# Second-layer queries and keys as stacked 64-row operands, scored by two products in different halves of the array

**Profile.** One profiled execution on the slowest core, in us unless ns is written; L12 is line 12 of the kernel. 1 busy time (PEld: TensorE's weight loads), 2 busy tenths in 40 slices (PEclk: granted clock), 3 DMA queues, 4 the chain that ended last, 5 costly groups with the idle time before them and its releaser, 6 DMA issues.

```text
span 1681.4 us, 43596 instructions
## 1 busy us (share of the span) xinstructions
PE 1539.8 (92%) x16777; PEld 1147.6 (68%) x16777; DVE 1344.3 (80%) x2547; ACT 1216.3 (72%) x1697; POOL 1249.7 (74%) x1039
## 2 busy tenths in 40 slices
PE   4889999999999999999999999999999999999865
PEld 2557777776777767777677777777767777677654
DVE  2578888888888888888888888888888888888853
ACT  2477777777777777777777777777777777777643
POOL 5997877877788777778777778778777887777500
PEclk9999999999999999999999999999999999999986
DMA  2699999999999999999999999999999999999954
GB/s 58 114 170 197 185 185 203 196 193 191 194 187 187 202 189 189 199 191 193 190 196 194 191 194 184 190 203 194 194 187 195 187 190 202 190 177 190 183 111 93
DMA packets 1081117, 305.20 MB, mean 182 GB/s; under 512 B 1067952, under 2 KB 1068624, under 8 KB 1080912
## 3 DMA queue, kind: packets, MB, share of 16 engines
q1 hardware_dynamic: 1079760, 302.41, 101.7%
q10 hardware_dynamic: 1152, 0.00, 0.0%
HBM read 17.13 MB, written 16.78 MB: 20 GB/s over the span
## 4 chain that ended last, share of the span: by engine, by line
PE 43%; ACT 26%; DVE 16%; issue 12%; POOL 2%; DMA 1%; ACTq 0%; POOLq 0%; DVEq 0%; SPq 0%
DVE nmax L493 9%; ACT scores L403 9%; ACT prob L398 8%; PE mixed L698 7%; PE mixed L700 7%; PE mixed L699 7%; PE scores L659 4%; PE scores L684 4%; PE bank_w L766 4%; ACT k_odd L432 3%; PE scores L661 3%; PE scores L660 3%; PE bank_t L719 3%; ACT v_head L450 2%; PE bank_w L756 2%
## 5 line engine op out<-in xcount | busy, mean ns | idle before, releaser
L698 PE MATMUL mixed<-v_head,pt 128*128 128x129 f16 x4096 | 724.8, 224 | 2.5 <-DMA pt<-rows 2.5
L700 PE MATMUL mixed<-v_head,pt 128*128 128x129 f16 x4096 | 724.5, 221 | 0.0
L699 PE MATMUL mixed<-v_tail,pt 128*128 128x128 f16 x4096 | 724.3, 220 | 0.0
L493 DVE TENSOR_REDUCE nmax<-scores 128x1 f32<-128x1024 f32 x512 | 602.9, 1217 | 64.7 <-PE scores L684 45.2
L306 POOL TENSOR_TENSOR rows<-prob,rows 128x1024 f16<-128x1024 f32 x256 | 545.0, 2129 | 21.4
L403 ACT ACTIVATE scores<-scores,nmax 128x1024 f32<-128x1024 f32 x256 | 278.6, 1088 | 343.1 <-DVE nmax L493 343.1
L301 POOL TENSOR_SCALAR rows<-prob 128x1024 f16<-128x1024 f32 x256 | 267.1, 1043 | 269.0 <-ACT prob L398 265.4
L507 DVE SCALAR_TENSOR_TENSOR rows<-scores,rows 128x1024 f16<-128x1024 f32 x256 | 313.5, 1225 | 153.0 <-ACT rows L410 153.0
L699 PEld LDWEIGHTS mixed<-v_tail,pt 128*128 128x128 f16 x4096 | 408.0, 100 | 2.9 <-issue 0.3
L698 PEld LDWEIGHTS mixed<-v_head,pt 128*128 128x128 f16 x4096 | 400.7, 98 | 5.0 <-DMA pt<-rows 3.9
L700 PEld LDWEIGHTS mixed<-v_head,pt 128*128 128x128 f16 x4096 | 398.8, 97 | 0.0
(11 more groups left out here) (93 smaller groups left out, 1922.8 us busy)
## 6 DMA issues: line engine op xcount, KB each, us to landing
x_raw<-in_x_dram SPq DMA_DIRECT2D x32, 512.0 KB, 4.7
out_dram<-y SPq DMA_DIRECT2D x64, 256.0 KB, 2.9
pt<-rows SPq DMA_TRANSPOSE x512, 4.7
w_qkv<-in_L_conv_qkv_w_dram SPq DMA_DIRECT2D x3, 64.0 KB, 3.9
w_proj<-in_L_conv_proj_w_dram SPq DMA_DIRECT2D x1, 64.0 KB, 3.8
w_v<-in_L_conv_Wv_dram SPq DMA_DIRECT2D x1, 64.0 KB, 3.6
b_qk<-in_L_conv_bk_dram SPq DMA_DIRECT2D x4, 0.1 KB, 2.2
b_qk<-in_L_conv_bq_dram SPq DMA_DIRECT2D x2, 0.1 KB, 3.0
```

Source lines behind the costliest of these rows:

```text
L493: nc.vector.reduce_max(nmax[layer][:, t:t + 1], scores[layer][:, :], AX.X, negate=True).then_inc(maxed[layer], 1)
L698: mm(mixed[l][:, 0:C + 1], head, vh[:, im.p, m, 0:C + 1], start=(m == 0), stop=False)
L699: mm(mixed[l][:, 0:C], head, vt[:, im.p, m, :], start=False, stop=False)
L700: done = mm(mixed[l][:, 0:C + 1], tail, vh[:, im.p, m, 0:C + 1], start=False, stop=(m == TILES - 1))
```

**Old kernel.**

| | before |
|---|---|
| median of three runs (lowest to highest) | 1681.65 us (1681.08 to 1683.28) |
| the profiled execution's own time | 1683.15 us |
| its span | 1681.4 us |
| busy: TensorE, VectorE, ScalarE, GpSimd | 1539.8, 1344.3, 1216.3, 1249.7 us |
| shares of the chain of waits: TensorE, ScalarE, VectorE, issue | 43%, 26%, 16%, 12% |
| layer 1's score products (L684) | 512, mean 382 ns |
| granted TensorE clock, mean of the span | 0.985 of full speed |

**Task.**

```python
# layer 0: group norm, attention with 128 channels, projection, residual
x = _L0_conv_ref(x, ...)
# layer 1, CQK = 16
q = jnp.einsum('bchw,dc->bdhw', x, Wq) + bq[None, :, None, None]
k = jnp.einsum('bchw,dc->bdhw', x, Wk) + bk[None, :, None, None]
v = jnp.einsum('bchw,dc->bdhw', x, Wv) + bv[None, :, None, None]
attn = jax.nn.softmax(jnp.einsum('bdi,bdj->bij', q, k), axis=-1)
out = jnp.einsum('bcj,bij->bci', v, attn)
return gamma[0] * out + x
```

**Change tried.** The projection of each half now fills all 128 rows: for the first half of the positions rows 0 to 63 are the keys four times and rows 64 to 127 the queries four times, for the second half the other way round. One ScalarE operation writes the masked head of all rows, one VectorE operation subtracts it from all rows. As a query tile has to meet the keys of both halves, ScalarE copies each half's queries to the other 64 partitions, one slot later. A tile's two score products contract 64 rows each, one over partitions 0 to 63 and one over 64 to 127. The setup gets more small loads, copies and masks (29 loads for 19). Cut to its core:

```diff
-        qk1 = sb("qk1", [C, 2, 2, N], F16)
-        k_odd = sb("k_odd", [C, HALF], F16)
+        qk1 = sb("qk1", [C, 2, 3, HALF], F16)
+        qk1_masked = sb("qk1_masked", [C, HALF], F16)
...
-            def qk1_head_out(im, h):
-                cols = slice(h * HALF, (h + 1) * HALF)
+            def qk1_mask_out(im, h):
                 act.wait_ge(qk1_made, im.n * 2 + h + 1)
-                nc.scalar.activation(qk1[0:32, im.p, Q_SIDE, cols], bank_w[0:32, :], ACT.Identity,
-                                     bias=b1_qk[0:32, 0:1], scale=1.0).then_inc(qk1_headed, 1)
-                nc.scalar.activation(k_odd[64:128, :], bank_w[64:128, :], ACT.Identity,
-                                     bias=b1_odd[64:128, 0:1], scale=odd[64:128, 0:1]).then_inc(qk1_headed, 1)
+                nc.scalar.activation(qk1_masked[:, :], bank_w[:, :], ACT.Identity, bias=b1_masked[:, h:h + 1],
+                                     scale=masks[:, h:h + 1]).then_inc(qk1_headed, 1)
+
+            def qk1_copy(im, h):
+                act.wait_ge(qk1_tailed, im.n * 2 + h + 1)
+                queries, copy = ((slice(64, 128), slice(0, 64)), (slice(0, 64), slice(64, 128)))[h]
+                nc.scalar.activation(qk1[copy, im.p, 2, :], qk1[queries, im.p, h, :],
+                                     ACT.Copy).then_inc(qk1_copied, 1)
...
                 for k in range(8):
+                    for h in range(2):
+                        if im := at(it, k, QK1_AT[h] + 1):
+                            qk1_copy(im, h)
                     if tile := tile_at(it, k, EXP[1]):
                         exponent1(*tile)
...
             def qk1_tail_out(im, h):
-                cols = slice(h * HALF, (h + 1) * HALF)
-                dve.wait_ge(qk1_headed, im.n * 4 + h * 2 + 1)
-                nc.vector.scalar_tensor_tensor(out=qk1[32:64, im.p, Q_SIDE, cols], in0=bank_w[0:32, :],
-                                               scalar=b1_qk[0:32, 0:1], in1=qk1[0:32, im.p, Q_SIDE, cols],
-                                               op0=ALU.add, op1=ALU.subtract)
-                dve.wait_ge(qk1_headed, im.n * 4 + h * 2 + 2)
-                nc.vector.scalar_tensor_tensor(out=qk1[0:64, im.p, K_SIDE, cols], in0=bank_w[64:128, :],
-                                               scalar=b1_qk[64:128, 0:1], in1=k_odd[64:128, :], op0=ALU.add,
+                dve.wait_ge(qk1_headed, im.n * 2 + h + 1)
+                nc.vector.scalar_tensor_tensor(out=qk1[:, im.p, h, :], in0=bank_w[:, :], scalar=b1_qk[:, h:h + 1],
+                                               in1=qk1_masked[:, :], op0=ALU.add,
                                                op1=ALU.subtract).then_inc(qk1_tailed, 1)
...
                 if t == 0:
-                    pe.wait_ge(qk1_tailed, im.n * 2 + 2)
-                ns = slice(t * C, (t + 1) * C)
-                for h in range(2):
-                    cols = slice(h * HALF, (h + 1) * HALF)
-                    done = mm(scores[1][:, cols], qk1[:, im.p, Q_SIDE, ns], qk1[:, im.p, K_SIDE, cols],
-                              start=True, stop=True)
+                    pe.wait_ge(qk1_copied, im.n * 2 + 2)
+                half, ns = t // PER_HALF, slice((t % PER_HALF) * C, (t % PER_HALF + 1) * C)
+                for h, low in enumerate((slice(0, 64), slice(64, 128))):
+                    queries = half if h != half else 2
+                    done = mm(scores[1][:, h * HALF:(h + 1) * HALF], qk1[low, im.p, queries, ns],
+                              qk1[low, im.p, h, :], start=True, stop=True)
...
-                mm(bank_w[:, :], w1_qk_t[:, :], x1[:, im.p, h * HALF:(h + 1) * HALF],
+                mm(bank_w[:, :], w1_qk_t[:, h, :], x1[:, im.p, h * HALF:(h + 1) * HALF],
```

More of the change, by code:

```diff
@@ L107, in build @@
         w1_qk = sb("w1_qk", [2 * CQK, C])
-        w1_qk_t = sb("w1_qk_t", [C, C])
+        w1_qk_t = sb("w1_qk_t", [C, 2, C])
         w1_v = sb("w1_v", [C, C])
@@ L117, in build @@
         bias0 = sb("bias0", [C, 1])
-        b1_qk = sb("b1_qk", [C, 1])
-        b1_odd = sb("b1_odd", [C, 1])
-        odd = sb("odd", [C, 1])
+        b1_qk = sb("b1_qk", [C, 2])
+        b1_masked = sb("b1_masked", [C, 2])
+        masks = sb("masks", [C, 2])
+        mask_parts = sb("mask_parts", [C, 4])
         b1_v = sb("b1_v", [C, 1])
@@ L163, in build @@
         waited_sp = sem("waited_sp")
-        zeroed = sem("zeroed")
         consts_made = sem("consts_made")
@@ L186, in build @@
         qk1_tailed = sem("qk1_tailed")
+        qk1_copied = sem("qk1_copied")
         v1_made = sem("v1_made")
@@ L205, in build @@
         block = ctx.enter_context(nc.Block())
-        N_LOADS = 19
-        SETUP_DVE_ALL = 14
+        N_LOADS = 29
+        SETUP_DVE_ALL = 20
         def swings(im, t):
@@ L262, in _ @@
                 sp.dma_start(dst, src).then_inc(setup_loaded, 16)
-            sp.wait_ge(zeroed, 1)
-            for r, src in ((0, bq), (16, bq), (64, bk), (80, bk), (96, bk), (112, bk)):
-                sp.dma_start(b1_qk[r:r + CQK, :], col(src)).then_inc(setup_loaded, 16)
+            for h in range(2):
+                for r in range(8):
+                    src = bk if (r < 4) == (h == 0) else bq
+                    sp.dma_start(b1_qk[r * CQK:(r + 1) * CQK, h:h + 1], col(src)).then_inc(setup_loaded, 16)
             every_iteration(body)
@@ L271, in _ @@
         def _(pool):
-            nc.gpsimd.memset(b1_qk[:, :], 0.0).then_inc(zeroed, 1)
-            nc.gpsimd.memset(w1_qk_t[:, :], 0.0).then_inc(consts_made, 1)
             nc.gpsimd.memset(ident[:, :], 0.0).then_inc(consts_made, 1)
             nc.gpsimd.memset(group_mean[:, :], 1.0 / GROUP).then_inc(consts_made, 1)
-            pool.wait_ge(consts_made, 3)
+            pool.wait_ge(consts_made, 2)
             nc.gpsimd.affine_select(out=ident[:, :], in_=ident[:, :], compare_op=ALU.not_equal, fill=1.0,
@@ L283, in _ @@
             nc.gpsimd.memset(minus_half[:, :], -0.5).then_inc(consts_made, 1)
-            pool.wait_ge(consts_made, 6)
+            pool.wait_ge(consts_made, 5)
             nc.gpsimd.affine_select(out=gm, in_=gm, compare_op=ALU.is_ge, fill=0.0, base=GROUP - 1,
@@ L289, in _ @@
             nc.gpsimd.memset(v1_head[:, :, :, C:VW], 1.0).then_inc(consts_made, 1)
-            nc.gpsimd.memset(qk1[:, :, :, :], 0.0).then_inc(consts_made, 1)
             def stand_apart():
@@ L464, in body @@
                         if im := at(it, k, QK1_AT[h]):
-                            qk1_head_out(im, h)
+                            qk1_mask_out(im, h)
                         if im := at(it, k, V1_AT[h]):
@@ L485, in _ @@
             act.wait_ge(setup_dve, SETUP_DVE_ALL)
-            act.wait_ge(consts_made, 10)
+            act.wait_ge(consts_made, 8)
             every_iteration(body)
@@ L596, in setup @@
                 dve.wait_ge(setup_pe, 5)
-                dve.wait_ge(consts_made, 10)
-                for r, s in ((0, 0), (16, 0), (64, 1), (80, 1), (96, 1), (112, 1)):
-                    done = nc.vector.tensor_copy(w1_qk_t[:, r:r + CQK], scores[1][:, s * CQK:(s + 1) * CQK])
-                done.then_inc(setup_dve, 1)
[L601 to L604, removed]
+                dve.wait_ge(consts_made, 8)
+                for h in range(2):
+                    for r in range(8):
+                        src = CQK if (r < 4) == (h == 0) else 0
+                        done = nc.vector.tensor_copy(w1_qk_t[:, h, r * CQK:(r + 1) * CQK],
+                                                     scores[1][:, src:src + CQK])
+                done.then_inc(setup_dve, 1)
+                low, high = ident[:, 0:64], ident[:, 64:128]
+                odd = lambda v: v.rearrange("p (g e) -> p g e", e=32)[:, :, CQK:2 * CQK]
+                for j, cells in enumerate((odd(low), high[:, 32:64], low[:, 32:64], odd(high))):
+                    axes = AX.XY if j in (0, 3) else AX.X
+                    nc.vector.tensor_reduce(mask_parts[:, j:j + 1], cells, axes, ALU.add).then_inc(setup_dve, 1)
+                dve.wait_ge(setup_dve, 12)
+                for h in range(2):
+                    nc.vector.tensor_tensor(masks[:, h:h + 1], mask_parts[:, 2 * h:2 * h + 1],
+                                            mask_parts[:, 2 * h + 1:2 * h + 2], ALU.add).then_inc(setup_dve, 1)
+                dve.wait_ge(setup_dve, 14)
+                for h in range(2):
+                    nc.vector.tensor_tensor(b1_masked[:, h:h + 1], masks[:, h:h + 1], b1_qk[:, h:h + 1],
+                                            ALU.mult).then_inc(setup_dve, 1)
                 dve.wait_ge(setup_pe, 6)
@@ L607, in setup @@
                                         ALU.mult, ALU.mult).then_inc(setup_dve, 1)
-                dve.wait_ge(setup_dve, 11)
+                dve.wait_ge(setup_dve, 17)
                 nc.vector.scalar_tensor_tensor(out=w_tail[:, 2, :], in0=scores[1][:, 2 * C:3 * C],
@@ L774, in gn_product @@
                     else:
-                        pe.wait_ge(consts_made, 7)
```

(7 more changed lines are left out.)

**Estimate beforehand.** No single engine bounds the slots: a loop of ScalarE's exponential, both layers' scores and row maxima does, with TensorE binding projection slots for stretches. 1681.65 - 23 - 10 - 5 gives about 1644 us, range 1595 to 1695.

**After the run.** Faster: a run takes 2.8% less time than it did.

The changed kernel took 1634.8 us, median of four executions (1633.06, 1633.07, 1636.54, and one of 2142.6 us at a granted clock of 0.656, which is left out of the ratio and of all that follows; the other three had 0.986 to 0.988), against 1681.37 us before. The ratio is 0.9719, 95% interval 0.9699 to 0.9738: 47.3 us saved on 1682 us, 44 to 51 us by the interval. The profiled execution took 1633.07 us, its span is 1630.8 us.

What follows compares the result with a forecast made beforehand.

Steps and rivals of the forecast that it cites:

- The first half of the queries and keys: On the loop ahead of the next row maximum: 2.09 us becomes 1.38 us, saving 23 us in 32 images.
- The second half: ScalarE's 0.77 us is on the chain, but TensorE has scores beside it: 0.3 us counted, 10 us in all.
- The copy costs nothing: New ScalarE copy, at most about 0.69 us twice an image, falls in ScalarE's 1.3 us a tile idle before row maximum.
- The two products: Layer 1's score products: overlap saves up to 0.2 us a tile, less row-count changes; net 0.02 us, 5 us in all.
- The strongest way to a slower kernel: TensorE empties at row-count changes, twice a tile: 77 us lost against 33 gained, 1725 us; chance of slower 0.24.

**Why the prediction was right, and where its terms were off.**

The kernel became faster mainly because layer 1's queries and keys take two operations in series instead of three. With this new making and the score products left at 128 rows, the kernel took 1645.2 us beside 1682.2 us before, 37 of the 47 us gained. The products in two halves of the array brought the rest, 7 to 10 us. The forecast of 1644 us missed the measured 1634.8 us by 9 us, with three terms too small (by 3, 7 and 2 us) and one cost of 4 us left out. A slot below is the time from one start of layer 0's exponential to the next, eight an image; the loop is ScalarE's exponential, TensorE's scores, VectorE's row maximum and ScalarE again; "before" is the kernel before the change.

- *The first half of the queries and keys stands in the loop through the row maximum, and its series gets 0.71 us shorter.* Right, and a little small: its slot went from 6.70 to 5.89 us, 0.81 us, 26 us in 32 images, and just as much with the old 128-row products. With one ScalarE operation put back, 0.55 us on the chain, the slot took 6.44 us and nothing else moved. The two operations left took 0.68 and 0.75 us on the chain, close to the 0.69 us each that was assumed. Three steps became two in time because ScalarE lost one operation; the VectorE operation that went as well had run beside ScalarE's second one (850.44 to 851.18 us, beside 850.43 to 851.20 us). The chain's steps account for 0.66 us (2.09 for 1.43 us); the other 0.15 us lay between the steps and in a small operation ahead of the row maximum, and the prediction did not have it.
- *The second half counts 0.3 us only, as TensorE has scores to do beside it.* This term was mis-sized. With the making alone changed, its slot and the next together got 0.53 us shorter (13.13 to 12.60 us), 17 us instead of 10. That TensorE's scores set a limit there is right, but the limit lay further off. Before, the row maximum began 3.45 us after the slot's exponential, right behind the subtraction; with the making alone changed it waited 0.16 us for layer 1's score products and began after 2.88 us. So 0.57 us were to be had before TensorE's work held it up, not 0.3 us, and the next slot took 0.04 us back. ScalarE's operation put back in this half as well, 0.55 us long on the chain, cost a further 0.27 us an image: 0.14 us of it went into the wait for the products, and the next slot took another 0.14 us back. No run put back the whole old series with operations of their old length, so how the 0.57 us divide between the operations and the gaps between them is not shown. In the changed kernel the scores' pair ends at 855.74 us and the row maximum starts at 855.78 us, so by this row a shorter making alone brings nothing more in this slot.
- *The copy costs nothing.* The trace bears it out: after the copy ScalarE still waits for the row maximum, 0.57 us where the first half is made and 0.35 us where the second is (there the copy ends at 856.69 us), and no instruction is shown waiting for the copy. It was not tested by itself.
- *The two products give a net 0.02 us a tile.* TensorE's own stretch did shrink by 0.02 us, from 0.65 to 0.63 us. The term was still too small, and its 5 us came near for another reason than the one given: the pair ends 0.10 us earlier, and the loop through the row maximum takes that. Three slots of eight got 0.10 us shorter against 128-row products, a fourth 0.08 us, and two took 0.10 us each back. That is 7 us by the slots and 10 us by the two runs; the slots do not show the rest, and the two profiled executions also differ by 6.4 us behind the last exponential, where their granted clocks were 0.82 and 0.76.
- *Not counted: the setup.* Ten more small loads and the masks put layer 0's first scores 4.4 us later.
- *The strongest way to a slower kernel, TensorE emptying at each change of row count at 0.26 us a time.* It does lose time there, 0.10 us each. With both products in the same half, so that nothing overlaps, the pair's stretch was 0.84 us and the kernel took 1672.4 us: the overlap gives 0.21 us a tile and just covers the two changes. The Trainium skill's page "TensorEngine Tiling (Array Packing)", section "Tiling Modes", says that a change of tiling mode drains TensorE, and that different tiles run in parallel. The trace agrees that time is lost at the change, with 0.31 us from a 128-row product to the pair instead of 0.22 us, though that is less than the 0.38 us of the product's record; and it agrees on the second, as a pair in two halves kept TensorE busy for 0.39 us and a pair in the same half for 0.60 us.

By slots the sum is 26 us from the first half, 17 us from the second and 7 us from the products, less 4.4 us of setup: 46 us, against 47 us measured (44 to 51). That they agree within 1 us is partly chance, as the stretch behind the last exponential, which no term has, took 91.8 us before and 84.2 us after in the profiled executions, at granted clocks of 0.75 and 0.82.

**What to carry to other kernels.**

An operation that prepares data for a later stage is priced by what stands behind it in each engine's program order; here that was the row maximum, for both halves, though the data was not needed until later. Two half-height products between full-height ones gain little engine time, since each change of row count cost 0.10 us and the overlap gave 0.21 us; their earlier end is what the waiting engine feels, and whether a longer run of them between two changes brings more was not tried. An operation put back as an experiment must read from the same memories as the one taken out, or it measures something else.

**What the runs showed of the hardware.**

A VectorE operation on 32x512 whose two large operands both lay in SBUF took 1.28 us beside GpSimd work, and 0.74 us at its shortest. In the run that put a ScalarE and a VectorE operation back ahead of the first half's subtraction it started at 847.52 us, while GpSimd ran from 847.22 to 848.26 us, and ended 0.54 us after that. The subtraction, which reads one operand from PSUM, took 0.75 us under the same GpSimd work (in the run that put back ScalarE's operation alone it started at 815.38 us, while GpSimd ran from 814.80 to 815.84 us). The Trainium skill's page "SBUF — State Buffer", section "SBUF: two separate sides", says that a VectorE operation with two SBUF inputs and a GpSimd operation that reads SBUF lock each other out for a whole instruction; the trace agrees, with 0.54 us left after GpSimd's end. GpSimd's next operation, which started 0.45 us ahead of the VectorE operation's end, took 2.44 us, where the same one took 2.13 us beside the subtraction.

Operations in a row on one engine did not always overlap. Before the change ScalarE's operation on partitions 0 to 31 ran from 849.74 to 850.40 us, and the next, on partitions 64 to 127, started 0.03 us after its end. In the run that put back ScalarE's operation alone, the same operation ran from 839.03 to 839.69 us, and the next, on all partitions, started 0.09 us ahead of its end. That the partitions make the difference is not tested.
